# Recurrent output product one chunk behind, experts' rows summed in their own block, and the mean of the last norm added by GpSimd

**Trace summary.** The page is one execution under the profiler, slowest core; times in us unless marked ns, Lnnn a source line. Parts: engine busy times, 40 slices in busy tenths (PEclk is TensorE's granted clock), DMA queues, the critical chain, the costliest instruction groups (busy, mean ns, idle before and its releaser), DMA issues. The chain is left out here.

```text
span 2151.0 us, 32583 instructions
## 1 busy us (share of the span) xinstructions
PE 1810.2 (84%) x10940; PEld 1120.9 (52%) x10940; DVE 1534.2 (71%) x2811; ACT 1032.9 (48%) x2145; POOL 825.5 (38%) x563
## 2 busy tenths in 40 slices
PE   7868787877799999777699999996887979896799
PEld 4334444443467666333344444446543746564599
DVE  6669999974788887476566666656544369997893
ACT  4866666641688787324556656550112211112542
POOL 1367778751422221000377777760000003331242
PEclk9979999999899999899799999998999989998899
DMA  2034334312866664030267655436202043332740
GB/s 67 5 122 142 122 116 147 115 59 64 181 161 149 158 155 116 29 125 1 66 218 229 198 187 186 158 89 223 96 0 92 19 142 120 116 119 97 247 135 18
DMA packets 138155, 257.39 MB, mean 120 GB/s; under 512 B 30661, under 2 KB 94822, under 8 KB 135318
## 3 DMA queue, kind: packets, MB, share of 16 engines
q1 hardware_dynamic: 120358, 212.16, 32.9%
q0 software_dynamic: 13824, 37.77, 5.6%
q10 hardware_dynamic: 3808, 5.38, 1.0%
HBM read 205.82 MB, written 49.44 MB: 119 GB/s over the span
## 5 line engine op out<-in xcount | busy, mean ns | idle before, releaser
L1825 POOL TENSOR_TENSOR soft_share<-soft_power,soft_total 128x1024 f32<-128x1024 f32 x28 | 69.3, 2475 | 436.0 <-DVE soft_total L1867 436.0
L2569 POOL DMA_INDIRECT moe_xg<-moe_tok,moe_where x144 | 154.2, 1071 | 170.0 <-POOLq L2177 126.5
L2627 PE MATMUL moe_up_ps<-moe_w_tile,moe_xT 128*64 128x352 f32 x1152 | 193.1, 479 | 0.9 <-issue 0.8
L2678 ACT ACTIVATE moe_w_tile<-moe_w 128x1216 f32 x144 | 175.1, 1217 | 22.6 <-issue 21.1
L1321 ACT ACTIVATE xattn_prob<-xattn_sm,xattn_least 112x375 f32<-112x375 f32 x256 | 154.6, 605 | 53.1 <-DVE xattn_least L1230 49.8
L2575 POOL DMA_INDIRECT moe_y<-moe_y_sb,moe_where x144 | 153.4, 1065 | 62.3 <-issue 40.9
L1230 DVE CUSTOM_DVE_ANT_0 xattn_sm<-xattn_s_ps,xattn_mask 112x375 f32<-112x375 f32 x256 | 137.9, 544 | 48.7 <-PE xattn_s_ps L1123 25.5
L717 POOL TENSOR_TENSOR mamba_x_state<-mamba_x_state,mamba_cx_all 128x896 f32<-128x896 f32 x64 | 133.4, 2084 | 80.4 <-DVE mamba_x_state L743 80.4
L1133 PE MATMUL xattn_pt_ps<-ident,xattn_prob 112*125 112x112 f32 x768 | 130.7, 279 | 21.0 <-ACT xattn_pt L1327 12.9
L1133 PEld LDWEIGHTS xattn_pt_ps<-ident,xattn_prob 112*125 112x125 f32 x768 | 112.0, 189 | 60.6 <-ACT xattn_prob L1321 43.1
L711 POOL TENSOR_TENSOR xn<-mamba_u,mamba_b_all 128x896 f32<-128x896 f32 x64 | 133.8, 2093 | 9.5 <-DMA mamba_b_all<-mamba_b 8.7
(11 more groups left out here) (352 smaller groups left out, 4186.3 us busy)
## 6 DMA issues: line engine op xcount, KB each, us to landing
moe_w<-moe_w SPq DMA_DIRECT2D x64, 480.0 KB, 3.5
soft_w<-soft_w SPq DMA_DIRECT2D x16, 1024.0 KB, 5.9
mamba_b_all<-mamba_b SPq DMA_DIRECT2D x32, 448.0 KB
mamba_cx_all<-mamba_c SPq DMA_DIRECT2D x32, 448.0 KB
mamba_cy_all<-mamba_c SPq DMA_DIRECT2D x32, 448.0 KB, 4.6
moe_f_part<-moe_y SPq DMA_DIRECT2D x14, 1024.0 KB, 5.4
soft_logits<-soft_logit SPq DMA_DIRECT2D x28, 512.0 KB, 2.6
soft_logit<-soft_logits SPq DMA_DIRECT2D x14, 1024.0 KB, 5.1
```

The lines of the kernel that those rows point to most:

```text
L2569: pool.indirect_dma_start(xg[:, 2 * s + i], None, tok_dram, bass.IndirectOffsetOnAxis(ap=where[:, 0, t:t + 1], axis=0)).then_inc(gathered[ ...
L2627: mm = pe.matmul(up_ps[n * HALF:(n + 1) * HALF, i, 0:2 * I], xT[:, s % 2, at:at + HALF], w_tile[:, s, i, n, h * 2 * I:(h + 1) * 2 * I], st ...
L2678: place_weights = weight_placer(act, 0, lambda to, src: act.activation(to, src, ACT.Copy))
```

**Timings so far.**

- time, median of 3 runs: 2157.06 us (2156.72 to 2160.1)
- profiled execution: 2153.01 us, span 2151.0 us
- busy: PE, DVE, ACT, POOL: 1810.2, 1534.2, 1032.9, 825.5 us
- mean granted TensorE clock: 0.942
- recurrent block, after its norm: starts 1549.8, output products 1566.7 to 1636.8 us
- sum of the experts' rows: starts 1467.4, last add 1528.6 us
- last norm, tile Block, dispatch: start 1719.3, 1738.8, 1750.6 us
- VectorE in a step of the dispatch (1.21, 1.92, 0.35, 1.85, 1.83 us): a new step each 7.07 us, no idle time
- GpSimd, tensor_tensor of 128x896 f32 (page, line 717): 2084 ns
- VectorE in the recurrent block (lines 1458, 1461, 1464, 1468): 0.60, 0.63, 1.09, 0.62 us

**Computes.**

```python
def _layernorm(x, axis=-1, eps=1e-05):
    m = jnp.mean(x, axis=axis, keepdims=True)
    v = jnp.var(x, axis=axis, keepdims=True)
    return (x - m) / jnp.sqrt(v + eps)
...
# routed experts: top 8 of 64, weighted sum of their rows
routed = jnp.einsum('eth,te->th', expert_out, rw)
shared = _mlp(x, Sg, Su, Sd)
out = (routed + shared).reshape(B, S, H)
...
# recurrence (here h_t = sigmoid(-gate_t) h_{t-1} + sigmoid(gate_t) (relu(hidden_t) + 0.5))
hg = jnp.einsum('bsd,de->bse', x, W_hg)
hidden, gate = jnp.split(hg, 2, axis=-1)
...
out = jnp.einsum('bse,ed->bsd', h, W_out)
...
# soft experts, the last block
logits = (jnp.einsum('tzd,ed->tze', x, phi_w) + phi_b).reshape(t, z, n, p)
D = jax.nn.softmax(logits, axis=3)
C = jax.nn.softmax(logits, axis=2)
X_tilde = jnp.einsum('tznp,tzd->npd', D, x)
...
Y = jnp.einsum('tznp,npH->tzH', C, Y_tilde)
```

**Patch.** The output product of a chunk is issued after two channel blocks of the next chunk, with two buffers of state, and waits for each scan by itself. In the experts the weights, fetch, sum and add move from a second Block into the first, on tiles laid over buffers that are free by then; the wait for the stored rows moves from GpSimd to SyncE. The last norm also spreads the kept mean (`g.mean`) and ScalarE copies it to SBUF; GpSimd adds it to `x` in the steps 1, 3, 5 and 7 of the dispatch instead of VectorE in the tile Block. Code that only moves is left out.

```diff
             var = k.ps(ctx, "ln_var", [P, 512])
+            if whole:
+                kept = k.ps(ctx, "ln_kept", [P, 2, 512])
+                mean_spread, mean_copied = k.sem("ln_mean_spread"), k.sem("ln_mean_copied")
 
             parts = [slice(w * CW // 2, (w + 1) * CW // 2) for w in range(2)]
...
                     mm.then_inc(self.mean_ready, 1)
+
+                def spread_kept(i):
+                    wait(pe, mean_copied, i - 1)
+                    at = slice(i * rows, i * rows + 1)
+                    pe.matmul(kept[:, i % 2, 0:CW], g.ones[at], g.mean[at], start=True, stop=True, tile_position=(i * rows, 0)).then_inc(mean_spread, 1)
+
+                for i in range(2 if whole else 0):
+                    spread_kept(i)
                 for i in range(NCH):
                     pe.wait_ge(self.squared, base + i + 1)
                     for h in range(DH):
                         mm = pe.matmul(var[i * rows:(i + 1) * rows, 0:CW], g.mean_w[:, 0:rows], sq[:, i, h], start=(h == 0), stop=(h == DH - 1), tile_position=(0, i * rows))
                     mm.then_inc(self.var_ready, 1)
+                for i in range(2, NCH if whole else 0):
+                    spread_kept(i)
                 for w, part in enumerate(parts):
...
                     act.activation(sq[:, i], xc[i], ACT.Square).then_inc(self.squared, 1)
+
+                def copy_kept(i):
+                    act.wait_ge(mean_spread, i + 1)
+                    act.activation(whole[:, chunk(i, CW)], kept[:, i % 2, 0:CW], ACT.Copy).then_inc(mean_copied, 1)
+
+                for i in range(2 if whole else 0):
+                    copy_kept(i)
                 act.wait_ge(self.var_ready, base + NCH)
                 act.activation(rstd[:], var[:, 0:CW], ACT.Sqrt, bias=g.eps[:]).then_inc(self.std_ready, 1)
+                for i in range(2, NCH if whole else 0):
+                    copy_kept(i)
...
         fed = k.sb(ctx, "gru_fed", [P, DIC, CW])
-        state = k.sb(ctx, "gru_state", [P, DIC, CW])
+        state = k.sb(ctx, "gru_state", [P, 2, DIC, CW])
         hid = k.ps(ctx, "gru_hid", [P, 2, 512])
         gat = k.ps(ctx, "gru_gat", [P, 2, 512])
...
         def _(pe):
             pe.wait_ge(loaded, 32)
+
+            def hidden_and_gate(j, c):
+                n = DIC * j + c
+                wait(pe, raised, n - 1)
+                for h in range(DH):
+                    mm = pe.matmul(hid[:, c % 2, 0:CW], w[:, h, c * P:(c + 1) * P], g.xn[:, h, chunk(j, CW)], start=(h == 0), stop=(h == DH - 1))
+                mm.then_inc(hidden_ready, 1)
+                wait(pe, forget_done, n - 1)
+                for h in range(DH):
+                    mm = pe.matmul(gat[:, c % 2, 0:CW], w[:, h, DI + c * P:DI + (c + 1) * P], g.xn[:, h, chunk(j, CW)], start=(h == 0), stop=(h == DH - 1))
+                mm.then_inc(gate_ready, 1)
+
+            def project_out(j):
+                for m in range(DH):
+                    wait(pe, added, DH * (j - 1) + m + 1)
+                    for c in range(DIC):
+                        pe.wait_ge(scanned, DIC * j + c + 1)
+                        mm = pe.matmul(acc[:, m, 0:CW], w_out[:, c, m * P:(m + 1) * P], state[:, j % 2, c], start=(c == 0), stop=(c == DIC - 1))
+                    mm.then_inc(out_ready, 1)
+
             for j in range(NCH):
                 for c in range(DIC):
-
-                    pe.wait_ge(raised, DIC * j + c - 1) if c >= 2 else pe.wait_ge(raised, DIC * j)
-                    for h in range(DH):
-                        mm = pe.matmul(hid[:, c % 2, 0:CW], w[:, h, c * P:(c + 1) * P], g.xn[:, h, chunk(j, CW)], start=(h == 0), stop=(h == DH - 1))
-                    mm.then_inc(hidden_ready, 1)
-                    pe.wait_ge(forget_done, DIC * j + c - 1) if c >= 2 else pe.wait_ge(forget_done, DIC * j)
-                    for h in range(DH):
-                        mm = pe.matmul(gat[:, c % 2, 0:CW], w[:, h, DI + c * P:DI + (c + 1) * P], g.xn[:, h, chunk(j, CW)], start=(h == 0), stop=(h == DH - 1))
-                    mm.then_inc(gate_ready, 1)
-                pe.wait_ge(added, DH * j)
-                pe.wait_ge(scanned, DIC * (j + 1))
-                for m in range(DH):
-                    for c in range(DIC):
-                        mm = pe.matmul(acc[:, m, 0:CW], w_out[:, c, m * P:(m + 1) * P], state[:, c], start=(c == 0), stop=(c == DIC - 1))
-                    mm.then_inc(out_ready, 1)
+                    hidden_and_gate(j, c)
+                    if c == 1 and j > 0:
+                        project_out(j - 1)
+            project_out(NCH - 1)
 
         @block.scalar
         def _(act):
@@ -1439,7 +1470,7 @@
                 for c in range(DIC):
                     act.wait_ge(gate_ready, DIC * j + c + 1)
 
-                    act.wait_ge(scanned, DIC * j)
+                    wait(act, scanned, DIC * (j - 1) + c + 1)
                     act.activation(z[:, c], gat[:, c % 2, 0:CW], ACT.Sigmoid).then_inc(z_done, 1)
 
                     src = gat[:, c % 2, 0:CW].rearrange("p (b l) -> p b l", l=L)
@@ -1449,23 +1480,32 @@
         @block.vector
         def _(dve):
             dve.memset(forget[:].rearrange("p c (b l) -> p (c b) l", l=L)[:, :, 0:1], 0.0).then_inc(cleared, 1)
-            for j in range(NCH):
-
-                dve.wait_ge(out_ready, DH * j)
-                for c in range(DIC):
-                    n = DIC * j + c + 1
-                    dve.wait_ge(hidden_ready, n)
-                    dve.tensor_scalar(fed[:, c], hid[:, c % 2, 0:CW], 0.0, 0.5, ALU.max, ALU.add).then_inc(raised, 1)
-                    dve.wait_ge(raised, n)
-                    dve.wait_ge(z_done, n)
-                    dve.tensor_tensor(fed[:, c], fed[:, c], z[:, c], ALU.mult).then_inc(fed_done, 1)
-                    dve.wait_ge(fed_done, n)
-                    dve.wait_ge(forget_done, n)
-                    dve.tensor_tensor_scan(state[:, c], forget[:, c], fed[:, c], 0.0, ALU.mult, ALU.add).then_inc(scanned, 1)
+
+            def scan(j, c):
+                n = DIC * j + c + 1
+                wait(dve, scanned, n - DIC)
+                dve.wait_ge(hidden_ready, n)
+                dve.tensor_scalar(fed[:, c], hid[:, c % 2, 0:CW], 0.0, 0.5, ALU.max, ALU.add).then_inc(raised, 1)
+                dve.wait_ge(raised, n)
+                dve.wait_ge(z_done, n)
+                dve.tensor_tensor(fed[:, c], fed[:, c], z[:, c], ALU.mult).then_inc(fed_done, 1)
+                dve.wait_ge(fed_done, n)
+                dve.wait_ge(forget_done, n)
+                wait(dve, out_ready, DH * (j - 1))
+                dve.tensor_tensor_scan(state[:, j % 2, c], forget[:, c], fed[:, c], 0.0, ALU.mult, ALU.add).then_inc(scanned, 1)
+
+            def add(j):
                 for m in range(DH):
                     dve.wait_ge(out_ready, DH * j + m + 1)
                     x = g.x[:, m, chunk(j, CW)]
                     dve.tensor_tensor(x, acc[:, m, 0:CW], x, ALU.add).then_inc(added, 1)
+
+            for j in range(NCH):
+                for c in range(DIC):
+                    if c == 2 and j > 0:
+                        add(j - 1)
+                    scan(j, c)
+            add(NCH - 1)
 
 
...
@@ -1706,21 +1746,16 @@
                     sp.wait_ge(circ_loaded[j], 16)
 
 
-def token_tiles(k, g, name, tok, whole=False):
+def token_tiles(k, g, name, tok):
 
     nc = k.nc
     turned, copied = k.sem(f"{name}_turned"), k.sems(f"{name}_copied", 2)
     with ExitStack() as ctx:
         ps = k.ps(ctx, f"{name}_ps", [P, 4, 512])
-        mean = k.ps(ctx, f"{name}_mean", [P, NCH, 512])
-        mean_spread = k.sem(f"{name}_mean_spread")
         block = ctx.enter_context(nc.Block())
 
         @block.tensor
         def _(pe):
-            for i in range(NCH if whole else 0):
-                at = slice(i * P // NCH, i * P // NCH + 1)
-                pe.matmul(mean[:, i, 0:CW], g.ones[at], g.mean[at], start=True, stop=True, tile_position=(i * P // NCH, 0)).then_inc(mean_spread, 1)
             for t in range(TT):
 
                 wait(pe, copied[t % 2], t // 2 - 1)
@@ -1734,10 +1769,6 @@
             for t in range(0, TT, 2):
                 dve.wait_ge(turned, t + 1)
                 dve.tensor_copy(tok[:, t], ps[:, t % 4, 0:D]).then_inc(copied[0], 1)
-            for i in range(NCH if whole else 0):
-                dve.wait_ge(mean_spread, i + 1)
-                x = g.x[:, :, chunk(i, CW)]
-                dve.tensor_tensor(x, x, mean[:, i, 0:CW].unsqueeze(1).to_broadcast([P, DH, CW]), ALU.add)
 
         @block.scalar
...
@@ -1769,6 +1800,7 @@
             tok = k.sb(c1, "soft_tok", [P, TT, D])
             phi = k.sb(c1, "soft_phi", [P, DH, NP_])
             phi_b = k.sb(c1, "soft_phi_b", [P, NP_])
+            whole = k.sb(c1, "soft_mean", [P, T])
 
             def prefetch(sp):
                 sp.dma_start(phi[:], ins["soft_phi"].rearrange("(h p) n -> p h n", p=P)).then_inc(loaded, 16)
@@ -1776,8 +1808,8 @@
                 for n in range(EC):
```

(108 more changed lines are left out.)

1 line of the change is left out of this document (added).

**Effect.**

| | before | after |
|---|---|---|
| time, median of 4 runs | 2158.58 us (2156.72 to 2161.14) | 2124.80 us (2122.57 to 2132.57) |
| profiled execution, its span | 2153.01, 2151.0 us | 2126.14, 2124.2 us |
| mean granted TensorE clock | 0.942 | 0.946 |

The account below looks back on a forecast made before the run. TensorE was taken to pace the recurrent stage and VectorE the dispatch. Savings of 10 (recurrent), 2.5 (mean) and 0.5 us (experts' sum) made 13, taking 2157 to 2144 us, range 2137 to 2150.

Parts of the forecast that it names:

- only the block's end goes, about 0.5 us: Experts' sum: the fetch still waits for the last stored rows, so merging the Blocks saves only about 0.5 us.
- The other half of the step: Experts' sum: the fetch still needs 5.4 us to land, and VectorE's earlier start is worth little.
- VectorE's head start: Experts' sum: worth little, since VectorE waited for TensorE after the first tile anyway.
- four adds at 0.7 to 1 us each give about 3 us back: Dispatch: GpSimd's four mean adds slow VectorE's subtraction, 1.86 us beside GpSimd against 1.23 us, costing about 3 us.
- the add and its spreads (5.9 us): Before the dispatch: VectorE's 4.07 us mean add and 1.88 us of spread matmuls go, saving 5.9 us.
- The 0.3 us expected to come back in the norm: Last norm: two of the spreads and copies stand before the root, costing 0.3 us.
- Three pauses of 2.58 us: Recurrent stage: three of TensorE's four waits for the last scan go, saving 7.7 us.
- 2.3 us in the last chunk: Recurrent stage, last chunk: six output product instructions of 0.39 us fit into the scan wait, saving 2.3 us.
- VectorE kept up: Recurrent stage: VectorE has 11 us of work in TensorE's 18, so it follows the shorter pace.
- The way to a slower end: GpSimd's adds stall VectorE 2.1 us each and TensorE's recurrent clock drops: 8 and 10 us back, near 2162 us; slower 0.01.

**Why the prediction was wrong.**

The direction was right, the size was not: 13 us were forecast (2144 us, range 2137 to 2150) and 31.7 us came, to 2124.8 us. Each part alone on the kernel before gained 13.3 us (recurrent output product one chunk behind), 6.7 us (experts' rows summed in their own Block) and 11.6 us (the mean moved), each with an interval of some 3 to 4 us to either side. The prediction gave the parts 10, 0.5 and 2.5 us. The main cause of the gain is that waits between engines went away that no work filled: by the traces about 10 us of TensorE's wait for the last scan, 7.8 us in front of the experts' sum, and 5.9 us of the mean's add and spreads. Some 5 us more came from TensorE, which computed faster behind the pauses that were gone or by the execution's chance. The largest single error is the end of one Block, priced at 0.5 us, which cost over 7. Against the 30.6 us of the traces' stretches the forecast of 13 lacked 7.3 us there, 3 us that it charged for GpSimd's adds, 5.2 us of TensorE's pace (1.7, 2.4 and 1.1, below), and some 2 us in small pieces.

**Experts' sum: the failed step was "only the block's end goes, about 0.5 us".** The prediction names no row for that size. This Block ends with GpSimd draining its DMA queue, behind the 144 gathers and 144 stores that it issues as indirect DMAs. The trace of before had the price: GpSimd's drain at that end takes 7.57 us, from 1459.6 to 1467.2 us, and no engine works from the end of the last store's issue at 1457.9 us to the fetch at 1467.4 us, where each of the last stores landed in 2.4 us. At the norm's line in the same trace GpSimd's drains take 0.04 us each. With the drain alone taken off the end of that Block in the kernel before, by one flag, the stretch from the last copy of rows to the first product of the sum fell from 18.1 to 10.7 us, and with the sum in the same Block it is 10.2 to 10.5 us. The rivals, the code of a new Block and GpSimd's own waits on semaphores, were still in that kernel. The drain itself stays in both, 7.57 us in the first and 10.06 us in the changed kernel, but beside the sum, where nothing waits for it. What in it takes this long no run shows. The other half of the step held: the fetch takes as long to land, and VectorE's head start changed nothing in the sum (55.8 and 55.7 us).

**The mean: the failed step was "four adds at 0.7 to 1 us each give about 3 us back".** They gave nothing back. With the add in all 28 steps instead of four, the time stayed (2147.6 us against 2147.0 us for the same kernel with four) and the dispatch grew by 1.8 us, where the step would have made it 17 to 24 us; 1.6 of these 1.8 us are slower products on TensorE at the very end. The slow subtraction had been read as a rate, 1.86 us beside GpSimd and 1.23 alone, to be paid for any overlap. It is a wait for the end of one instruction. In the changed kernel GpSimd's share multiplication runs from 1746.35 to 1748.82 us. VectorE's subtraction is shown from 1748.06 us and ends at 1749.90, 1.08 us behind the multiplication. GpSimd's add is shown from 1748.77 us and takes 3.08 us, to 1751.85, where it takes 2.09 us when nothing competes: the two take turns, an instruction at a time, and the wait lies inside the length that the profile shows. What VectorE does during the rest of the add, a bias from PSUM and a reduction of one SBUF tensor, keeps its 1.21 and 1.93 us. With the multiplication split in 22 and 10 groups the first piece ends about when the subtraction is due; the subtraction then took 1.23 us although the second piece was already waiting (it took up to 2.0 us, where the shortest took 0.9), which two engines slowing each other in proportion would not give. The kernel went from 2123.3 to 2113.0 us. The Trainium skill says the same in "SBUF — State Buffer", section "Who interferes with whom": a VectorE instruction with two SBUF inputs contends with a GpSimd instruction that reads SBUF, the shared ports are an exclusive lock, so that the one that issues second is blocked and not slowed, and tensor_reduce on trn2 does not contend. The trace agrees, with the durations above.

**The mean, second: the sum left out TensorE's clock.** It took off the add and its spreads (5.9 us) but not what their pause did. With VectorE's add in the way TensorE did nothing for 4.3 us, and the first logits ran at a mean granted clock of 0.61; without it at 1.00, and first logits to first bias took 3.8 us instead of 6.2. With the add left in place and four unread products on TensorE beside it, that stretch was also 3.8 us, so the 2.4 us are the clock's, not the add's. From the last add of the delay attention to the first tile copied another 2.3 us went: the 1.9 us of spreads, which were counted, and 0.5 us in which spreads of the norm ran faster, 0.66 us for eight instructions instead of 1.13. That 0.5 us is not the change's: this stretch is 21.3 or 23.5 us long in kernels with the change to the mean (apart from those with unread products in the norm) and 23.2, 23.6 or 25.3 without it, by the pace that TensorE had in it. The 0.3 us expected to come back in the norm did not show. The last stage's stretches add up to 10.3 us, and to 9.6 us between traces whose norm ran at the same pace.

**Recurrent block: the terms were right and one was missing.** Three pauses of 2.58 us and 2.3 us in the last chunk were to give 10 us; the stretch became 12.5 us shorter. From one output product to the next it is now 18.04 us instead of 20.86, so each pause gave 2.8 us. The missing term is the clock again: the first output product of before took 7.95 us, in 13 us at a mean clock of 0.87, and the later ones 6.25; after, all take 6.2. That is 1.7 us. It is not a fixed price: in seven other traces with the old recurrent code two of the four products were slow behind the same pause, and the stretch was 88.6 to 88.9 us instead of 87.5; in none with the new code is any. VectorE kept up, as said: it worked 40.6 of the 75.0 us. What the prediction did not see is how little of it needs the output product one chunk behind: with that left out, and only a wait for each scan by itself, the stretch was 75.9 us, against 75.0 with all of it. Six instructions of the product fill the wait and leave 0.23 us.

**The way to a slower end** that was named, GpSimd's adds stalling VectorE and a lower clock on a TensorE without pauses, did not happen on either count: the clock in the recurrent block was 0.97 after and 0.96 before.

**The dispatch itself** was 1.0 us shorter, and the traces say where: two groups of 16 products that stand behind pauses of 10.7 and 3.3 us in both kernels took 6.05 and 5.41 us before, 5.20 and 5.14 after, at mean granted clocks of 0.61 and 0.69 against 0.71 and 0.72. The change does not touch these pauses.

What stays open: why the clock falls behind some of the equal pauses and not behind others; and how much of a single time is chance, since TensorE reached the routed experts, ahead of which no part of the change lies, at 916.1 us in the trace before and at 922.8 us after.

**What to carry to other kernels.**

A wait that no work fills can be read straight from the trace: look at what every engine and the DMA do in it before giving it a price, the instructions that are not counted as busy included. A drain that no engine needs can be left to run beside the next work instead of in front of it. Count the pause's effect on TensorE's clock behind it as a term of its own, with a range, since it differs between executions. Before pricing an overlap of VectorE and GpSimd, look at which of VectorE's instructions it meets and whether they take turns; then choose the cut, so that one ends when the other is due. Try finer waits first: most of what a software pipeline brought here came from waiting for each scan instead of for all four.

**What the runs showed of the hardware.**

- Draining GpSimd behind its 288 indirect DMAs took 7.57 us in the kernel before, though each of the last stores landed in 2.4 us; with the drain off that Block's end the same stretch fell from 18.1 to 10.7 us, and a drain of 7.57 us ran at the next Block's line, beside other work. In the changed kernel it took 10.06 us, also beside other work.
- Loading numbers into an engine's registers depends on their size: 16 numbers took ScalarE's sequencer 1.02 us at 32 bits and 3.66 us at 16 bits, and the changed kernel took 2147.0 us instead of 2124.8. A run-time check of their bounds made the kernel before 2224.5 us, 66 more; a mask and an add showed no cost.
- Behind a pause of 4.3 us (before the dispatch) TensorE's next 6.2 us ran at a mean granted clock of 0.61, so for the most part at the lower of its two levels, 1.2 instead of 2.4 GHz. Behind four equal pauses of 2.6 us (recurrent block) one product ran partly at the lower level in the trace of before (7.95 us instead of 6.25), and two did in seven other traces of the same code.
- The Trainium skill's "TensorE: Matmul & The Clock Gate", section "HAM oscillation — how this bites in real kernels", tells of a kernel in which the work behind every wait starts slow. Behind the 4.3 us pause the trace agrees; behind the pauses of 2.6 us it was not every one.
- Unread products in more of the pauses shortened the sum from 54.8 to 52.9 us but brought nothing in the whole kernel (2112.7 against 2113.0 us).
